# An AdaLN block with degree-4 causal attention: the passage to the MLP moved into the attention, and the spacing of the DMA-summed powers changed

**Profile.** The page is one execution under the profiler, slowest core; times in us unless marked ns, Lnnn a source line. Parts: engine busy times, 40 slices in busy tenths (PEclk is TensorE's granted clock), DMA queues, the critical chain, the costliest instruction groups (busy, mean ns, idle before and its releaser), DMA issues. The chain is left out here.

```text
span 2925.7 us, 59089 instructions
## 1 busy us (share of the span) xinstructions
PE 2781.7 (95%) x24336; PEld 1292.7 (44%) x24336; DVE 2093.2 (72%) x2208; ACT 1715.5 (59%) x2204; POOL 386.1 (13%) x271
## 2 busy tenths in 40 slices
PE   6999969999999999999999986999999999999997
PEld 3888723333333333333333333344444444444443
DVE  3777668998889988998899876764545455555553
ACT  3676668898888888888888854422222222222221
POOL 2888810000000000000000000000000000000000
PEclk8999979999999999999999998999999999999999
DMA  4344446658455665557465542210101010101000
GB/s 160 101 109 113 125 107 156 150 131 190 111 151 130 136 153 135 139 132 175 124 146 132 127 101 100 81 43 1 44 1 44 1 44 0 44 1 44 1 15 15
DMA packets 198859, 271.31 MB, mean 93 GB/s; under 512 B 93776, under 2 KB 142928, under 8 KB 184784
## 3 DMA queue, kind: packets, MB, share of 16 engines
q0 software_dynamic: 19008, 125.84, 18.9%
q1 hardware_dynamic: 179600, 141.89, 17.1%
HBM read 111.97 MB, written 42.20 MB: 53 GB/s over the span
## 5 line engine op out<-in xcount | busy, mean ns | idle before, releaser
L905 ACT ACTIVATE squares<-pair_ps 128x1024 f32<-128x1024 f32 (+3 forms) x1152 | 1047.0, 961 | 133.2 <-PE pair_ps L806 129.2
L996 DVE TENSOR_TENSOR powers<-squares 128x2048 f32<-128x2048 f32 x404 | 907.5, 2283 | 103.4 <-ACT squares L905 101.7
L826 PE MATMUL pair_ps<-powers,v_grp 128*32 128x512 f32 (+3 forms) x4608 | 558.3, 559 | 14.5 <-ACT squares L905 14.5
L844 PE MATMUL pair_ps<-powers,ones 128*32 128x512 f32 (+3 forms) x3744 | 445.0, 550 | 0.0
L1342 ACT ACTIVATE silu<-ring,unscale 128x512 f32<-128x512 f32 x128 | 87.7, 685 | 531.7 <-PE ring L1239 531.7
L1239 PE MATMUL ring<-hT_mid,w_gate 128*128 128x512 f16 x1536 | 358.7, 384 | 21.6 <-DVE hid L1451 12.1
L1239 PE MATMUL ring<-hT_mid,w_up 128*128 128x512 f16 x1536 | 352.4, 379 | 0.0
L1253 PE MATMUL y_ps<-w_down,kept 128*128 128x512 f16 x1536 | 340.4, 382 | 10.6 <-DVE kept L1491 10.6
L1451 DVE SCALAR_TENSOR_TENSOR hid<-ring,unscale,silu 128x512 f32<-128x512 f32 x128 | 95.9, 749 | 298.2 <-ACT silu L1342 294.0
L806 PE MATMUL pair_ps<-q_stack,k_stack 128*32 128x512 f16 (+3 forms) x4096 | 280.1, 359 | 0.1
L1239 PEld LDWEIGHTS ring<-hT_mid,w_gate 128*128 128x128 f16 x1536 | 151.3, 99 | 209.4 <-issue 22.6
(11 more groups left out here) (151 smaller groups left out, 3080.0 us busy)
## 6 DMA issues: line engine op xcount, KB each, us to landing
power_sum<-powers POOLq DMA_DIRECT2D x108, 1024.0 KB, 7.9
k_stack<-qk_scr SPq DMA_DIRECT2D x112, 128.0 KB, 5.0
x_in<-in_x SPq DMA_DIRECT2D x32, 256.0 KB, 2.9
v_scr<-v_out SPq DMA_DIRECT2D x32, 256.0 KB, 2.6
qk_scr<-qk_round SPq DMA_DIRECT2D x32, 256.0 KB, 2.6
qk_scr<-qk_rest SPq DMA_DIRECT2D x32, 256.0 KB, 2.8
first_q<-qk_scr SPq DMA_DIRECT2D x64, 128.0 KB, 3.3
v_grp<-v_scr SPq DMA_DIRECT2D x32, 256.0 KB, 6.2
```

The costliest lines, as they stand in the source:

```text
L826: mm = pe.matmul(sums_ps(j)[hh * D:(hh + 1) * D, 0, n0:], v_grp[:, i, hh * D:(hh + 1) * D], both(powers, st, POWBUF)[:, hh, n0:], start=(i ...
L844: mm = pe.matmul(sums_ps(j)[hh * D:(hh + 1) * D, 1, n0:], ones[:, :], both(powers, st, POWBUF)[:, hh, n0:], start=(i == 0), stop=(st == ch ...
L905: act.activation(half(squares, u, SQBUF)[:, :, n0:], score_ps(u)[:, :, n0:], ACT.Square).then_inc(squares_ready, 1)
L996: dve.tensor_tensor(pw[:, :, :], sq[:, :, :], sq[:, :, :], ALU.mult).then_inc(dve_powers, 1)
```

**Starting point.**

| | us |
|---|---|
| median of 3 runs | 2925.84 (2923.8 to 2930.89) |
| profiled execution, its span | 2927.47, 2925.7 |
| TensorE busy in the span | 2781.7 (95%) |
| VectorE busy | 2093.2 (72%) |
| ScalarE busy | 1715.5 (59%) |
| from 460 to 800: TensorE, VectorE, ScalarE busy of 340 | 331.47, 302.87, 298.15 |
| from 60 to 340: TensorE, VectorE, GpSimd busy of 280 | 280.00, 202.57, 242.85 |
| from 1760 to 1780: TensorE busy of 20, its clock | 8.77, 0.57 |

**Computes.**

```python
mod = silu(c) @ wmod                       # six rows of 512: sa, ca, ga, sb, cb, gb
h = layernorm(x) * (1 + ca) + sa           # x: 4096 x 512
q, k, v = split(h @ w_qkv)                 # 16 heads of 32, rope, layernorm of q and k
a = tril((q @ k.T) ** 4)
x = x + ga * ((a / a.sum(-1)) @ v) @ w_out
h = layernorm(x) * (1 + cb) + sb
h = silu(h @ w_gate) * (h @ w_up)          # 512 -> 2048
h = keep the 2 largest of every 4 by absolute value
x = x + gb * (h @ w_down)
```

**Patch.** Steps summed by DMA: chunks 3 to 6 take every third off-diagonal step (i mod 3 = 1) where they took every fourth (i mod 4 = 2); chunks 2 and 7 stay. Each group has 33 such steps after, and 27 before. The survey of the weights moves to 16 steps of the projection, and the scales that follow from it to step 60 of the first group. In the last chunk of the last group ScalarE and VectorE split the first slices of `w_gate` and `w_up`. The first chunk's `w_out` projection stands ahead of the last four steps' numerators and denominators, its layer norm, transposes and modulation stand behind it, all in the attention block. Keys, values and the first MLP buffers share memory that lives through the kernel.

```diff
-        by_dma = [st for st in range(S) if st not in diagonals and steps[st][0] >= 2 and steps[st][1] % 4 == 2]
+        by_dma = [st for st in range(S) if st not in diagonals and
+                  (steps[st][1] % 3 == 1 if 3 <= steps[st][0] < NCH - 1 else steps[st][0] >= 2 and steps[st][1] % 4 == 2)]
 ...
             groups(pe, group)
+            project_first()
             for turn in range(S, S + WEIGH_LAG):
                 numerators(NG - 1, turn - WEIGH_LAG)
                 denominators(NG - 1, turn - WEIGH_LAG)
+            turn_first()
 ...
+            def project_first():
+                pe.wait_ge(first_att_loaded, 16)
+                pe.wait_ge(w_out_gated, KT)
+                for b in range(BPC):
+                    if b % PAIR == 0:
+                        pe.wait_ge(squares_ready, NG * U - SCOREBUF + 1 + b // PAIR)
+                    for k in range(NG):
+                        mm = pe.matmul(first_bank(b), first_att[:, k, b * P:(b + 1) * P], w_out[:, k, :],
+                                       start=(k == 0), stop=(k == NG - 1))
+                    mm.then_inc(projected, 1)
 ...
+                    for w in range(2):
+                        if g == NG - 1 and u % HALVES == 1 and 0 <= st - HIGH_AT[w] < KT:
+                            slice_high(w, st - HIGH_AT[w])
 ...
             corner(NG - 1, S - 1)
+            act.wait_ge(stat_step, 2 * BPC)
+            act.activation(std[:, :], mv[:, :, 1], ACT.Sqrt, bias=eps[:, :]).then_inc(std_ready, 1)
             take_totals(NG - 1, NCH - 1)
+            for k in range(KT):
+                act.wait_ge(xT_ready, k + 1)
+                act.activation(squares[:, k, :], turned_bank(k), ACT.Identity, bias=shift_b[:, k:k + 1],
+                               scale=scale_b[:, k:k + 1]).then_inc(turned_ready, 1)
+                act.activation(turned_parts[:, 0, k, :], turned_bank(k), ACT.Identity, bias=shift_b[:, k:k + 1],
+                               scale=scale_b[:, k:k + 1]).then_inc(high_ready, 1)
 ...
             groups(dve, group)
+            norm_first()
             normalise_last(NG - 1, NCH - 1)
-            dve.wait_ge(surveyed, 3 * PIECES * NG)
-            for t in range(3):
-                dve.tensor_reduce(own_max[:, t:t + 1], piece_max[:, t, :], axis=AX.X, op=ALU.max).then_inc(own_ready, 1)
+            turned_rest()
 ...
+                if surveys(s):          # projection, VectorE: 16 steps
+                    t = s - SURVEY
+                    wait(dve, piece_loaded[par], (t - par) * (3 * 8) + 3 * 16)
+                    dve.tensor_reduce(piece_max[:, bass.ts(t, 3)], weight_piece[par][:, :, :], axis=AX.X, op=ALU.max,
+                                      apply_absolute_value=True).then_inc(surveyed, 1)
 ...
-            project(0, BANKS)           # MLP, TensorE
-            turn(0, BANKS)
```

More of the change, by code:

```diff
@@ L37, with key_stack, values, first_slices @@
 QK_TOP = 2.0 ** 8
+STACK = HPG * CHUNK // 2
+SHARED = NCH * STACK + NB * P
+HALF_ROWS = 2
+PLANES = 4
+def key_stack(keep, c):
+    return keep["shared"][:, c * STACK:(c + 1) * STACK].bitcast(F16).rearrange("p (h n) -> p h n", h=HPG)
+def values(keep):
+    return keep["shared"][:, NCH * STACK:].rearrange("p (t e) -> p t e", e=P)
+def first_slices(keep):
+    return [keep["shared"][:, 2 * n * STACK:2 * (n + 1) * STACK].bitcast(F16)
+            .rearrange("p (r k a n) -> p r k a n", r=2, k=KT, a=PLANES) for n in range(2)]
+def first_turned(keep):
+    return keep["shared"][:, 4 * STACK:6 * STACK].bitcast(F16).rearrange("p (r k n) -> p r k n", r=2, k=KT)
+def staging(keep):
+    return [keep["shared"][:, (6 + n) * STACK:(7 + n) * STACK].rearrange("p (k n) -> p k n", k=HALF_ROWS) for n in range(2)]
+def first_rows(keep):
+    return keep["shared"][:, 8 * STACK:10 * STACK].rearrange("p (b e) -> p b e", b=BPC)
+def spare(keep, n):
+    return keep["shared"][:, 10 * STACK + n * CHUNK:10 * STACK + (n + 1) * CHUNK]
 def setup_phase(nc, keep, w_parts, ins):
@@ L218, in projection_phase @@
         v_out = [sb(f"v_out{i}", [P, E]) for i in range(2)]
+        weight_piece = [sb(f"weight_piece{i}", [P, 3, E]) for i in range(2)]
+        piece_max = sb("piece_max", [P, 16 * 3])
         xT_ps = pb("xT_ps", [P, KT, P])
@@ L255, in projection_phase @@
         rest_stored = [sem(f"rest_stored{i}") for i in range(2)]
+        piece_loaded = [sem(f"piece_loaded{i}") for i in range(2)]
+        surveyed = sem("surveyed")
         w_out_loaded = sem("w_out_loaded")
@@ L263, in projection_phase, with surveys @@
         qk_dst = qk_scr.rearrange("a (c p) n -> a p c n", p=P)
-        FIRST, PEELED, TAIL, LAST = -2, 6, NB - 4, NB + 2
+        weight_rows = [ins[w].rearrange("(p k) n -> p (k n)", p=P) for w in ("w_gate", "w_up", "w_down")]
+        FIRST, PEELED, TAIL, LAST = -2, 8, NB - 10, NB + 2
+        PIECES = 16
+        SURVEY = PEELED - 2
+        def surveys(s):
+            return s >= SURVEY and s < TAIL if isinstance(s, int) else True
         def live(t):
@@ L317, in step @@
                         sp.dma_start(x_in[dst][:, :], x_v[t]).then_inc(x_loaded[dst], 16)
+                if surveys(s):
+                    t = s - SURVEY
+                    wait(sp, surveyed, t - 1)
+                    for n in range(3):
+                        sp.dma_start(weight_piece[par][:, n, :], weight_rows[n][:, bass.ts(t, E)]).then_inc(piece_loaded[par], 16)
                 if live(s):
@@ L545, in attention_phase @@
         PIECE = CHUNK // PIECES
+        SCALE_STEPS = 16
         PACK = HPG * CHUNK // P
-        k_stack = [first_k] + [sb(f"k_stack{c}", [P, HPG, CHUNK], F16) for c in range(1, NCH)]
-        v_grp = sb("v_grp", [P, NB, P])
+        k_stack = [first_k] + [key_stack(keep, c) for c in range(1, NCH)]
+        v_grp = values(keep)
         q_stack = [first_q] + [sb(f"q_stack{i}", [P, HPG, CHUNK], F16) for i in range(1, QBUF)]
@@ L561, in attention_phase @@
         totals = [sb(f"totals{i}", [P, 2, CHUNK]) for i in range(2)]
-        weights = keep["feed"][:, :].rearrange("p (k e) -> p k e", k=KT)
         first_att = keep["feed"][:, :].rearrange("p (g n) -> p g n", g=NG)
-        piece_max = sb("piece_max", [P, 3, NG * PIECES])
-        own_max = sb("own_max", [P, 6])
+        ident, cols, eps, sizes = keep["ident"], keep["cols"], keep["eps"], keep["sizes"]
+        scale, unscale, shift_b, scale_b = keep["scale"], keep["unscale"], keep["shift_b"], keep["scale_b"]
+        bound = sb("bound", [P, 4])
+        power = sb("power", [P, 4])
+        inverse = sb("inverse", [P, 4])
+        root = sb("root", [P, 2])
+        kept_scale = sb("kept_scale", [P, 1])
+        raw_half = [keep["feed"][:, n * 2 * CHUNK:(n + 1) * 2 * CHUNK].rearrange("p (k n) -> p k n", k=HALF_ROWS) for n in range(2)]
+        slices = first_slices(keep)
+        rows, turned_parts = first_rows(keep), first_turned(keep)
+        xn = keep["feed"][:, :].rearrange("p (b e) -> p b e", b=BPC)
+        stats = sb("first_stats", [P, BPC, 6])
+        mv = sb("first_mv", [P, BPC, 2])
+        std = sb("first_std", [P, BPC])
+        rstd = sb("first_rstd", [P, BPC])
         pair_ps = [ctx.enter_context(nc.psum_tensor(f"pair_ps{i}", [P, PAIR, CHUNK], F32)) for i in range(SCOREBUF + 1)]
@@ L594, in attention_phase @@
         att_stored = [sem(f"att_stored{i}") for i in range(2)]
-        weights_loaded = sem("weights_loaded")
-        surveyed = sem("surveyed")
-        own_ready = sem("own_ready")
+        w_out_gated = sem("w_out_gated")
+        scale_step = sem("scale_step")
+        half_loaded = [sem(f"half_loaded{i}") for i in range(2)]
+        first_high = sem("first_high")
+        first_rest = sem("first_rest")
+        rows_loaded = sem("first_rows_loaded")
+        projected = sem("first_projected")
+        mid_ready = sem("first_mid_ready")
+        stat_step = sem("first_stat_step")
+        std_ready = sem("first_std_ready")
+        xn_ready = sem("first_xn_ready")
+        xT_ready = sem("first_xT_ready")
+        turned_ready = sem("first_turned_ready")
+        high_ready = sem("first_high_ready")
         sizes_ready = sem("sizes_ready")
@@ L741, in store, with load_half, load_rows, load_first_att @@
                 sp.dma_start(att_dst[g, :, j * CHUNK:(j + 1) * CHUNK], att[j % 2][:, :]).then_inc(att_stored[j % 2], 16)
-            def load_weights(g, t):
-                wait(sp, surveyed, (g * 3 + t) * PIECES)
+            def load_half(g, n):
+                w, h = n // 2, n % 2
+                wait(sp, first_rest, n - 1)
                 sp.sem_inc(load_open, 1)
-                sp.dma_start(weights[:, :, :], quarters[t][g]).then_inc(weights_loaded, 16)
+                sp.dma_start(raw_half[h][:, :, :], raw_first[w][:, h * HALF_ROWS:(h + 1) * HALF_ROWS, :]).then_inc(half_loaded[h], 16)
+            def load_rows(g, _):
+                sp.wait_ge(kv_free, spaces_free(BPC - 1))
+                sp.dma_start(rows[:, :, :], x_first).then_inc(rows_loaded, 16)
+            def load_first_att(g, _):
```

(146 more changed lines are left out.)

149 lines of the change are left out of this document (78 added, 71 removed).

**Forecast.** TensorE was taken to bound the kernel nearly everywhere, except between attention and MLP. Passage 19 plus attention 14 minus 6 for survey and split gave 27 us gained: 2899 us, range 2872 to 2922.

**After the run.** The edit cost 1.7% of the run time.

The kernel became slower: 2976.86 us median (2972.1 to 2979.92, four runs) against 2926.16 us, ratio 1.0167 with a 95% interval of 1.0149 to 1.0186. The profiled execution spans 2970.4 us, 44.7 more than before.

The account below looks back on a forecast made before the run.

Parts of the forecast that it names:

- The ring that was to absorb the lag: Attention, chunks 3 to 6: ring of eight steps absorbs most of the transfer chain's lag; 14 of 20.6 us counted.
- The strongest way to the other side: Attention, chunks 5 and 6: closer transfers slow to some 11.5 us, ring full, TensorE stalls 52 us; time about 2940 us.
- ScalarE's and VectorE's pace at the shorter step: Attention, chunks 3 to 6: full steps shrink from 2.58 to about 2.29 us on TensorE; ScalarE makes it wait more often.
- The 0.86 us of a left-out denominator: Attention: 24 more steps leave out denominators that hold TensorE 0.86 us each, 20.6 us at most.
- The passage: Between attention's last denominators and first gate product: projection moves ahead, layer norm hides, about 14 us stay; 19 us gained.
- The split of the first weight slices: Last chunk of the last group: loads ScalarE and VectorE above TensorE's pace for some steps; 3 us lost.
- The survey in the projection: Projection: about 1.8 us added to each of 16 steps, where VectorE has 2.7 us idle; 3 us allowed.

**Why the prediction was wrong.**

A gain of 27 us was forecast, and 51 us were lost. **The main cause is the serial chain of accumulating transfers.** With every third step summed by DMA, the links of one chain come about 8.1 us apart, each waiting for the one before to land, while three steps last 6.9 us on TensorE. A chunk whose sums go through seven or eight such links ends with its chain: chunk 6 of one group took 69.0 us with eight links where it took 64.2 with six. TensorE waited 27.3 us for last landings in attention. It waited another 24.3 us for VectorE's powers, 17.8 of them right after VectorE had waited for the reciprocals of a chunk's denominators, whose DMA round trip became longer; that these two belong together is read from the trace. Put back to every fourth step, the kernel with all the rest of the change took 2922.2 us instead of 2976.9; with two alternating sum buffers in three of the four groups, and as many transfers, it took 2935.2, and in those groups both waits fell below 1 us.

- **The ring that was to absorb the lag: wrong, and the step that failed.** The prediction saw the chain, and set 7.9 us for a landing against 6.9 us for three steps. (The 7.9 us is a median over copies and accumulations; the accumulations alone took 8.3 us.) It then took the ring of eight steps of powers to absorb most of that, and booked 14 us of gain in attention. Chunks 3 to 6 lost 52.1 us over the four groups instead. The ring does nothing for a chunk's end, where TensorE needs the last landing (27.3 us of waits). In chunks 5 and 6 the chain as a whole, links times 8.1 us, decides against the chunk: six links gave 48.6 us in a chunk of 64.2, eight give 64.8 against the 62.5 us that TensorE would need (64.2 less two denominators of 0.86). The ring also ran full (20.2 us of VectorE's waits, none before).
- **The reciprocals' round trip: not in the forecast.** VectorE's waits for the reciprocals rose from 24.1 to 68.4 us, up to 5.7 us at a time, and TensorE waited behind them. By the trace this is most of what chunk 3, with four links (32.4 us of chain), lost: 13 of the 52.1 us. With the old spacing in the same kernel these waits were 21.6 us. Why a chain with closer links makes the way of the reciprocals longer was not isolated.
- **The strongest way to the other side: right in direction, wrong in mechanism.** It named the same transfers, but slowing one another to 11.5 us. (Nor does its sum give its 2940 us: 52 us on top of 2899 are 2951.) Their median landing was 7.8 us after the change and 7.9 before (accumulations alone 8.2 and 8.3). It is enough that they wait for each other.
- **ScalarE's and VectorE's pace at the shorter step: not the limit.** With two alternating sum buffers, chunk 6 took 63.3 us in each group that had them, less than the 64.2 of before by what two spared denominators and one extra product leave (1.72 - 0.86).
- **The 0.86 us of a left-out denominator: right**, by the same 63.3 us.
- **The passage: right in mechanism, undersized.** The forecast was 19 us. From the last denominators to the first gate product it took 22.0 us with the projection counted in, after 48.4 before: 26.4 us gained. Layer norm hid behind the last four steps, and from the last denominators to the gate product 8 us passed, not the estimated 14. (The 15.5 us of projection in the forecast are 31 of its 32 products; the whole took 15.9 us before and 14.0 after.)
- **The split of the first weight slices: undersized.** 3 us were booked; the last chunk of the last group lost 15.3 us beside the projection. ScalarE waited 8.24 us in it for a load of `w_up` that was issued only when VectorE had used up the buffer, and TensorE 7.6 us for ScalarE. How much the order of these loads costs by itself was not tried.
- **The survey in the projection: undersized.** 3 us were booked; attention began 8.2 us later, and TensorE's waits for normalised rows rose from 14.8 to 21.7 us, the rise lying between 100 and 300 us, where the survey runs. VectorE also waited 13.1 us for pieces of the weights to land. No run put the survey back alone.
- **Left out of the forecast:** the groups' first chunks became 11.9 us shorter. TensorE's waits for queries fell from 10.6 to 2.8 us there; what gave the rest was not isolated. Chunk 2 of the first group became 4.5 us longer, and 4.7 with the old spacing, so this belongs to the other parts.

Without the spacing the other parts come to a small gain, ratio 0.9975 (0.9959 to 0.9991) to the kernel before.

The Trainium skill, "DMA: Bandwidth & Descriptors", section "Rules for kernel authors", says that an accumulating DMA reads its destination and writes it later, and that the next one on the same bytes has to wait for the earlier one's semaphore. That is the order this kernel keeps; no run here took the wait away.

**What to carry to other kernels.**

Before more work is handed to a chain of dependent DMAs, multiply its links by their measured distance and hold that against the stretch that has to end with the last landing; a buffer between producer and chain moves the stall, but does not shorten the chain. If the chain is too long, two alternating destinations halve it for the price of one more reduction at the end. Look also at the small transfers that others wait for: here an 8 KB store held the loads behind it 1.5 to 3.6 us before the change, and up to 5.6 us after it. And a load for the next phase, placed in a busy engine's stream, must have been issued a full landing before its use, or the whole engine stands.

**What the runs showed that was not expected.**

The kernel with two sum buffers, its 1 MB transfers only 6.6 us apart and so two in flight, had landings of 7.4 and 7.8 us in the median, no longer than the 7.8 us of the kernel in which each waited for the last. The Trainium skill, "DMA: Bandwidth & Descriptors", section "Anatomy of one DMA — SWDGE (gpsimd) path", fits about 2 us plus the bytes at 436 GB/s for a transfer issued from GpSimd, by which 1 MB would take an estimated 4.4 us. The copies that begin each chunk's sum come near it, 4.9 us in the median (4.5 to 8.6, after the change). The accumulations took 8.2 us (6.9 to 11.8), and for them the measurement decides.

A stall also costs on TensorE after it ends. After 9.56 us of waiting for the chain (after the change, chunk 5 of group 3, TensorE's timeline), the eight products against ones took 1.94 us, at a granted clock of 0.50 (1637.9 to 1639.9 us), which is the lower of its two levels. In the same chunk of group 1, after a wait of 2.33 us, they took 1.06 us at a clock of 1.00 (948 to 952 us). Over the whole chunk the granted clock was 0.94 in group 3 and 1.00 in group 1.

```profile
1637.90 1.94 PE L947 MATMUL pair_ps<-power_sum,ones 128*32 128x512 f32 x8 [9.56 <-DMA power_sum<-powers]
```
